# Matmuls of a zeroed block in the first gaps of TensorE, in a fused adaptive-layernorm attention and expert kernel

**Trace summary.** The page is one execution under the profiler, slowest core; times in us unless marked ns, Lnnn a source line. Parts: engine busy times, 40 slices in busy tenths (PEclk is TensorE's granted clock), DMA queues, the critical chain, the costliest instruction groups (busy, mean ns, idle before and its releaser), DMA issues.

```text
span 1761.0 us, 26233 instructions
## 1 busy us (share of the span) xinstructions
PE 1723.5 (98%) x8342; PEld 1447.0 (82%) x8342; DVE 1217.8 (69%) x2285; ACT 990.4 (56%) x1795; POOL 1007.3 (57%) x1657
## 2 busy tenths in 40 slices
PE   6999999997999999999999999999999999999998
PEld 4889888896788888888888888888888888888886
DVE  5777777767766666666666678766666666666666
ACT  3666666663555555555555556555555555555553
POOL 6644445344372838475564759383938475564843
PEclk9999999997999999999999999999999999999999
DMA  4100011002111111111212111213301011111201
GB/s 112 31 19 25 25 37 34 10 8 41 29 48 32 55 22 60 25 48 25 49 36 37 42 31 48 55 44 105 101 21 60 25 48 25 49 36 37 37 13 60
DMA packets 92041, 72.52 MB, mean 41 GB/s; under 512 B 11008, under 2 KB 90112, under 8 KB 91904
## 3 DMA queue, kind: packets, MB, share of 16 engines
q1 hardware_dynamic: 91760, 70.79, 15.6%
q10 hardware_dynamic: 144, 0.07, 0.0%
HBM read 62.32 MB, written 8.52 MB: 40 GB/s over the span
## 4 chain that ended last, share of the span: by engine, by line
PE 73%; DVE 1%; issue 1%; ACT 1%; DVEq 0%; ACTq 0%
PE bank L1347 13%; PE bank L1345 13%; PE bank L1346 13%; PE bank L1310 11%; PE bank L1312 11%; PE bank L1311 11%; PE bank L1357 0%; DVE h_lo L1521 0%; DVE y_sb L1544 0%; ACT p_u L1482 0%; ACT h_hi L1456 0%; DVE p_u L1616 0%; DVE t_sums L1500 0%; DVE t_sums L1505 0%; ACT L1452 0%
## 5 line engine op out<-in xcount | busy, mean ns | idle before, releaser
L1452 ACT ACTIVATE g_sb<-c_sb,b_cols 128x512 f32<-128x512 f32 x384 | 276.3, 719 | 401.8 <-DVE c_sb L1622 296.4
L1521 DVE TENSOR_TENSOR h_lo<-g_sb,h_hi 128x512 fp32r<-128x512 f32 x512 | 390.8, 784 | 101.3 <-ACT h_hi L1456 101.3
L1345 PE MATMUL bank<-h_hi,w_both 128*128 128x512 f32 x1024 | 398.7, 389 | 0.0
L1347 PE MATMUL bank<-h_lo,w_both 128*128 128x512 f32 x1024 | 398.5, 389 | 0.0
L1346 PE MATMUL bank<-h_hi,w_both 128*128 128x512 f32 x1024 | 398.4, 389 | 0.0
L1697 POOL TENSOR_TENSOR h2f<-h2f,y_sb 128x256 f32<-128x256 f32 x216 | 201.4, 968 | 285.9 <-DVE y_sb L1544 285.9
L1310 PE MATMUL bank<-t_hi,w_hi 128*128 128x512 f32 x896 | 352.4, 393 | 10.0 <-DVE t_lo L1510 3.1
L1311 PE MATMUL bank<-t_lo,w_hi 128*128 128x512 f32 x896 | 349.7, 390 | 0.0
L1312 PE MATMUL bank<-t_hi,w_lo 128*128 128x512 f32 x896 | 349.6, 390 | 0.0
L1456 ACT ACTIVATE h_hi<-c_sb,b_cols 128x512 fp32r<-128x512 f32 x384 | 272.2, 709 | 0.0
L1347 PEld LDWEIGHTS bank<-h_lo,w_both 128*128 128x128 f32 x1024 | 192.2, 188 | 40.1
(11 more groups left out here) (179 smaller groups left out, 2900.4 us busy)
## 6 DMA issues: line engine op xcount, KB each, us to landing
w_raw<-w_dram SPq DMA_DIRECT2D x128, 256.0 KB, 3.0
g_rows<-gates_scratch SPq DMA_DIRECT2D x32, 512.0 KB, 8.7
x_sb<-x_dram SPq DMA_DIRECT2D x32, 128.0 KB, 2.2
x_scratch<-x_sb SPq DMA_DIRECT2D x32, 128.0 KB, 1.7
t_sums<-x_scratch SPq DMA_DIRECT2D x4, 512.0 KB, 3.5
out_dram<-t_sums SPq DMA_DIRECT2D x4, 512.0 KB, 3.1
h2f<-x_scratch SPq DMA_DIRECT2D x4, 512.0 KB, 3.6
wmod_raw<-wmod_dram SPq DMA_DIRECT2D x4, 256.0 KB, 3.6
```

Of the source, the lines that this page charges most:

```text
L1345: nc.tensor.matmul(o, w_hi, h_hi[:, ring, :], start=first, stop=False, skip_group_check=True)
L1347: done_ = nc.tensor.matmul(o, w_hi, h_lo[:, ring, :], start=False, stop=last, skip_group_check=True)
L1452: nc.scalar.activation(g_sb[:, m % 2, :], source, ACT.Gelu_apprx_tanh, bias=bias).then_inc(act_g, 1)
L1521: nc.vector.tensor_tensor(h_lo[:, m % RING, :], g_sb[:, m % 2, :], h_hi[:, m % RING, :].bitcast(F32), ALU.subtract).then_inc(dve_lo, 1)
```

**Timings so far.**

- time, median of 3 runs: 1766.22 us (1763.44 to 1767.31)
- the profiled execution: time, span: 1762.8 us, 1761.0 us
- TensorE busy, share of the span: 1723.5 us, 98%
- VectorE, ScalarE, GpSimd busy: 69%, 56%, 57%
- TensorE busy in 0 to 20 us: 6.9 us
- TensorE busy in 20 to 50 us: 24.0 us
- GpSimd busy in 20 to 40 us: 17.5 us
- mean granted TensorE clock, whole span: 0.991
- the same in 30 to 35 and 35 to 40 us: 0.90 and 0.76
- the same in 120 to 430 us: 0.97

**Computes.**

```python
mod = (silu(c) @ wmod).reshape(2, 6, 1, 256)
sa, ca, ga, sb, cb, gb = (mod[:, n] for n in range(6))
ga, gb = (sign(g) * maximum(abs(g), 0.25) for g in (ga, gb))
h = layernorm(x) * (1 + ca) + sa             # x: 2 x 2048 x 256
x = x + ga * attention(h, Wq, Wk, Wv, Wo)    # causal, 2 heads of 128, one K and V, rotary angles
h = layernorm(x) * (1 + cb) + sb
x = x + gb * experts(h, Wg, bg, Wt, bt, W1, b1, W2, b2)   # 8 experts, 256 -> 1024 (gelu) -> 256
```

**Modification.** VectorE zeroes a 128x128 block as its first instruction. TensorE then multiplies this block by itself, in float32, into columns of the o_ps bank that no one reads: 10 times before its first stage, and before later stages where the build-time model shows a gap of over 600 ns ahead of TensorE's stage, up to 45 us of model time, as many as fill 60% of this gap at 215 ns each. By the model's gaps of 2970, 1315, 1261 and 1343 ns this is 8 before the transpose of the first tile, 3 before its projection, 3 before the transpose of its rotated tile, and 3 before the projection of the third tile. The order of the stages stays.

```diff
+FIRST_FILL = 10
+FILL_UNTIL, FILL_SHARE, FILL_NS = 45000, 0.6, 215
...
-ORDER, _ = order_stages(PATIENCE)
+ORDER, ENDS = order_stages(PATIENCE)
+def idle_fill():
+    fill, free = {}, 1000.0
+    for stage in ORDER["PE"]:
+        length = next(n for engine, n, _ in parts_of(stage) if engine == "PE")
+        gap = ENDS[(*stage, "PE")] - length - free
+        free = ENDS[(*stage, "PE")]
+        if free < FILL_UNTIL and gap > 600:
+            fill[stage] = int(FILL_SHARE * gap / FILL_NS)
+    return fill
+FILL = idle_fill()
...
+            idle = sb("idle", [P, P])
...
+                pe.wait_ge(dve_idle, 1)
+                for n in range(FIRST_FILL):
+                    nc.tensor.matmul(o_ps[:, 2 * P:3 * P], idle[:], idle[:], start=(n == 0), stop=False,
+                                     skip_group_check=True)
                 pe.wait_ge(s_pre_d, 4)
                 pe.wait_ge(l_ident, 16)
                 for stage in ORDER["PE"]:
                     kind, i, g = stage
+                    for _ in range(FILL.get(stage, 0) if stage != ORDER["PE"][0] else 0):
+                        nc.tensor.matmul(o_ps[:, 2 * P:3 * P], idle[:], idle[:], start=False, stop=False,
+                                         skip_group_check=True)
...
+                nc.vector.memset(idle[:], 0.0).then_inc(dve_idle, 1)
                 dve.wait_ge(act_c, 1)
```

More of the change, by code:

```diff
@@ L361, in adaln_block @@
         s_st = [sem(f"s_st{i}") for i in range(2)]
-        s_pre_d, act_c = sem("s_pre_d"), sem("act_c")
+        s_pre_d, act_c, dve_idle = sem("s_pre_d"), sem("act_c"), sem("dve_idle")
         pe_pre, dve_pre, act_pre = sem("pe_pre"), sem("dve_pre"), sem("act_pre")
```

**Forecast.** In the first 30 us TensorE was taken to wait for data, with only its slow pace from 17.5 to 24 us to gain from. 1766.2 - 1.2 (earlier clock rise) = 1765.0 us, range 1761.0 to 1768.0 us.

**After the run.** Run time stayed within half a per cent, down by 0.15%.

The changed kernel took 1762.48 us (median of 22 runs, 1761.58 to 1767.0); the kernel before, timed beside it, took 1766.22 us (22 runs). The ratio is 0.9985, with a 95% interval of 0.9979 to 0.9992: about 2.6 us faster, between 1.4 and 3.7 us. That is the difference of the means (1765.88 and 1763.20 us); the medians, in runs that spread over 5 to 6 us, lie 3.74 us apart. The profiled execution of the changed kernel took 1761.61 us, with a span of 1759.7 us; that of before took 1762.8 us.

A forecast was written before the change was run, and what follows sets the result against it.

The forecast's parts named there:

- The first product off the path: Start of TensorE's work: a faster rows' product gains nothing, its result waits behind a normalisation; eight fillers, 3.4 us, cost nothing.
- The clock falls again before the transpose: Behind the early fillers: 3 to 5 us of idle time remain before the first tile's transpose, so the clock is low again.
- The rise some 2 us sooner, worth 1.2 us: First projection and gates: three fillers close the gap ahead, so the clock rises some 2 us sooner, worth about 1.2 us.
- The wait ahead of the third projection taken only as cover: Third projection's wait of 2.87 us for hT_lo: it hides 0.65 us of three fillers ahead of the first rotated transpose.
- GpSimd absorbs part: GpSimd, nearly always busy from 20 to 40 us, may absorb part of the 1.2 us gain; no size given.
- The strongest way to a slower kernel: Attention stage: the shifted start lets TensorE's clock fall once or twice more, some 2 us each, ending near 1770 us.
- The size against the noise: Whole kernel's time against before: within 0.2% 0.76, faster by over 0.2% 0.17, slower 0.07.

**Why the prediction was right or wrong.**

The main cause of the measured 0.9985 (0.9979 to 0.9992) is TensorE's clock in the first 45 us: it rose to its high level at about 18.9 us in place of 23.7 us and stayed there through the third projection, which made a lead of 1.24 us by 46 us that the changed kernel keeps to the end of its trace. With the same 27 filler instructions made 2 columns wide the ratio was 0.9996 (0.9987 to 1.0005), and none of 11 runs took less than 1763 us, against 14 of 22 with 128 columns, so the gain is not in the instructions, the semaphores or the layout. The effect seems to sit in the nine fillers from the first projection on, which alone gave 0.9989 (0.9979 to 0.9998); the 18 ahead of it alone gave 1.0 (0.9989 to 1.001). These two intervals overlap, so that the split is likely, not certain. Where the other 1.4 us of the timed gain of 2.6 us arise is not shown.

**The first product off the path: right.** The prediction said that a faster product of the rows gains nothing, since its result waits for a normalisation. It took 1.95 us in place of 3.75 us, and the transpose behind it came at 15.75 us in place of 15.52 us. The eight fillers behind it were priced at 3.4 us and took 1.95 us, as the clock was already high, and they were hidden either way. The three fillers ahead of the first rotated transpose, priced at 0.65 us, took 0.83 us and were hidden in the wait behind them, as the prediction had it.

**The clock falls again before the transpose: right.** The prediction left 3 to 5 us of idle time behind the fillers; it was 6.43 us, as the rows' product and the fillers were done sooner. After it the transpose took 0.69 us, as before, and the first products of the projection 0.63 us. The page "TensorE: Matmul & The Clock Gate" of the Trainium skill says, in the section "What's actually happening", that the throttled level is the default and activity releases it; the trace of the changed kernel agrees, with 0.63 us a product at 18.3 us and 0.39 us at 19.1 us.

**The rise some 2 us sooner, worth 1.2 us: the gain in the traces was of that size by luck, and the cause given for it was not enough.** In the first traces of the two kernels the clock rose near 18.9 us in place of 23.7 us, 4.8 us sooner and not 2. The second projection led by 2.17 us, the third by 1.47 us, and from 46 us to the end the lead was 1.24 us: an earlier rise and a loss on the way made up the 1.2 us. Against a second trace of the kernel before, in which the gates took 2.06 us, the rise is only some 2 us sooner. And the three fillers that the prediction held to be the cause, run alone, made the gates as fast as the change does (1.89 us) and left the time at 1.0002 (0.9993 to 1.0011).

**The wait ahead of the third projection taken only as cover: this step was incomplete.** The prediction used this wait of 2.87 us only to hide the cost of the fillers ahead of the rotated transpose. It is also a place where the clock can fall again, and with it goes all that an earlier rise has won. In a second trace of the kernel before, the clock fell there: the fourth projection started at 35.45 us, against 34.70 us in the first trace, though the third had started 0.58 us sooner. With the three fillers alone it started at 38.21 us. With all nine late fillers the third projection ran at the high level and the fourth started at 33.74 us, and in the changed kernel at 33.25 us. The sum counted 1.2 us from the first projection and the gates, and nothing for falls that no longer happen. That these are the difference between the forecast of 1765.0 us and the measured 1762.48 us is a reading of the traces, not shown. The same page of the Trainium skill, in "HAM oscillation — how this bites in real kernels", tells that long waits between bursts of matmuls bring the clock down so that the next burst starts slow. The second trace of before agrees, with 0.77 and 0.63 us a product behind an idle time of 2.82 us; the first, with 0.47 and 0.39 us behind 2.87 us, does not.

**GpSimd absorbs part: a part is absorbed, in VectorE.** Of the lead of 2.17 us at the second projection 0.7 us were gone at the third. VectorE's work on the output weights, between the two, started 2.18 us sooner, but took 4.27 us in place of 3.57 us, two of its instructions 1.10 and 1.09 us in place of 0.69 us each. They ran beside GpSimd's work; that this slowed them is argued, not shown. Another 0.23 us were lost by 46 us and not traced. The prediction had left the size open. **The strongest way to a slower kernel, more falls of the clock later in the attention stage: not seen in the changed kernel's trace, but real.** The run with nine late fillers fell once more, at 160 to 170 us (0.83), and went from a lead of 0.4 us to a lag of 1.2 us around it; with the six fillers alone, around the third projection, the lag grew by 1.6 us in the same place. The prediction's price for such a fall was 2 us.

**The size against the noise.** The chance of 0.76 for a change within 0.2% fits: the ratio is 0.15% below one. The difference is nevertheless measured, since its interval ends at 0.9992.

What stays open: how often the clock falls at the third projection in each kernel. Each trace is one run, and only two runs of before were traced, both faster than its median. That the 1.4 us by which the timed gain exceeds the lead in the traces come from falls that the fillers prevent at the third projection is argued from these traces and from the share of runs under 1763 us (14 of 22, against none of 22 in before, and 1 of 34 and 1 of 23 in the runs of before beside the experiments), not shown run by run. A rival fits as well: the losses at 165 us and near 410 us, 2.6 us together in the traces of the nine late fillers and of the six, may be rarer in the changed kernel than in before, and neither its trace nor the two of before shows them. Whether three and six fillers only work together, or the six do most of it, is not settled either: 0.9993 (0.9982 to 1.0003) for the six overlaps with both.

**What to carry to other kernels.**

In this kernel filler matmuls paid as a group of nine, in the last gap ahead of work on the critical path and around the next wait (0.9989); the 18 ahead of a wait of some 6 us brought nothing that could be measured (1.0). Look for the waits behind the stretch that is to be made faster, since a clock that rises sooner can fall again in the next one. And when a stretch depends on the clock, take more than one trace of the same kernel before pricing it: here two traces of one program had the gates at 3.42 and at 2.06 us.

**What the runs showed of the hardware.**

- The granted clock of a page is 1.00 until the first change that its record has. In before, 15 to 20 us show 1.00 while a projection product takes 0.63 us, the low level. The mean clock went from 0.991 in the trace of before to 0.989 in that of a kernel that is faster and rises sooner, because its record begins earlier, and means of kernels that differ at the start can't be compared.
- Matmuls of a block of zeros raised the clock: behind ten of them, 128 columns each, the rows' product took 1.95 us in place of 3.75 us. With 2 columns each it took 3.75 us, as without fillers.
- At the low level, products of only 2 columns suffer as well: the 16 records of the columns' product took 3.51 us in place of 1.89 us with the 18 early fillers alone.
